# Joins of the folded weights on VectorE without the one-element writes between their additions

**Profiler page.** One profiled execution on the slowest core, in us unless ns is written; L12 is line 12 of the kernel. 1 busy time (PEld: TensorE's weight loads), 2 busy tenths in 40 slices (PEclk: granted clock), 3 DMA queues, 4 the chain that ended last, 5 costly groups with the idle time before them and its releaser, 6 DMA issues.

```text
span 158.3 us, 3204 instructions
## 1 busy us (share of the span) xinstructions
PE 140.4 (89%) x1134; PEld 128.6 (81%) x1134; DVE 110.5 (70%) x557; ACT 96.3 (61%) x189; POOL 93.8 (59%) x100
## 2 busy tenths in 40 slices
PE   0999996809859578999999999999999999999995
PEld 0979773309859467999899999899999989999993
DVE  7483999999999999999029999605999560408000
ACT  8551799973747539256776857666695676660022
POOL 4777787777777777777777777777777200000000
PEclk9999999995999959699999999999999999999999
DMA  1999610001111001000111101011111000000000
GB/s 15 389 403 397 224 22 12 12 15 15 15 12 18 11 15 12 12 17 12 12 17 15 14 15 17 8 15 19 13 12 12 12 0 0 6 0 0 0 4 0
DMA packets 5052, 7.20 MB, mean 45 GB/s; under 512 B 1974, under 2 KB 3594, under 8 KB 4908
## 3 DMA queue, kind: packets, MB, share of 16 engines
q1 hardware_dynamic: 2060, 5.47, 9.3%
q0 software_dynamic: 2976, 1.53, 6.8%
HBM read 6.99 MB, written 0.00 MB: 44 GB/s over the span
## 4 chain that ended last, share of the span: by engine, by line
PE 58%; DVE 22%; issue 6%; ACT 5%; DMA 5%; POOL 4%
PE ring L717 24%; PE z_ps L734 20%; PE h_ps L775 5%; DVE pairs L483 4%; POOL emb L299 4%; DMA emb<-in_tbl,idx 4%; ACT diag L319 3%; PE h_ps L766 3%; DVE embT L466 3%; DVE w12t L554 2%; PE h_ps L727 2%; PE z_ps L751 2%; DVE own_w L503 2%; DVE own_w L515 1%; DVE kept L455 1%
## 5 line engine op out<-in xcount | busy, mean ns | idle before, releaser
L299 POOL DMA_INDIRECT emb<-in_tbl,idx x93 | 93.0, 1000 | 29.2 <-issue 28.0
L717 PE MATMUL ring<-diag,pairs 128*96 128x108 f32 (+1 forms) x512 | 51.7, 263 | 4.7 <-ACT diag L319 4.7
L717 PEld LDWEIGHTS ring<-diag,pairs 128*96 128x96 f32 (+1 forms) x512 | 50.4, 174 | 6.5 <-issue 5.1
L483 DVE TENSOR_TENSOR pairs<-embT 128x192 f32<-128x192 f32 (+12 forms) x104 | 36.0, 379 | 14.5 <-PE ring L717 14.0
L342 ACT COPY room_t<-ring 96x432 f32<-96x432 f32 (+1 forms) x64 | 33.1, 517 | 19.3 <-PE ring L717 19.3
L319 ACT COPY diag<-embT 32x224 f32<-32x224 f32 (+3 forms) x56 | 33.2, 593 | 1.6 <-DVE embT L466 0.7
L734 PE MATMUL z_ps<-room_t,w 124*128 124x128 f32 (+7 forms) x256 | 31.9, 285 | 0.0
L734 PEld LDWEIGHTS z_ps<-room_t,w 124*128 124x128 f32 (+7 forms) x256 | 30.8, 200 | 0.5
L466 DVE STREAM_TRANSPOSE embT<-emb 128x32 f32<-128x32 f32 x104 | 20.7, 225 | 5.1 <-DMA emb<-in_tbl,idx 4.9
L707 PE MATMUL ring<-w1f,room_t 128*128 128x352 f32 x52 | 16.4, 463 | 1.6 <-ACT F L324 1.6
L324 ACT COPY F<-ring 128x352 f32<-128x352 f32 x26 | 11.0, 457 | 8.1 <-PE ring L707 6.4
(11 more groups left out here) (68 smaller groups left out, 120.3 us busy)
## 6 DMA issues: line engine op xcount, KB each, us to landing
room_t<-in_w SPq DMA_DIRECT2D x6, 256.0 KB, 5.5
emb<-in_tbl,idx POOLq DMA_INDIRECT x93, 2.4
top<-in_top SPq DMA_DIRECT2D x1, 1026.5 KB, 12.9
w<-in_small SPq DMA_DIRECT2D x1, 896.0 KB, 5.1
w<-in_small SPq DMA_DIRECT2D x1, 640.0 KB, 6.8
wz_nat<-in_wz SPq DMA_DIRECT2D x1, 640.0 KB, 8.2
w_nat<-in_w SPq DMA_DIRECT2D x1, 352.0 KB, 3.1
room_t<-in_w SPq DMA_DIRECT2D x1, 128.0 KB, 7.4
```

Source lines behind the costliest of these rows:

```text
L299: nc.gpsimd.indirect_dma_start(emb[b % 2][:, f, :], None, tables[f], bass.IndirectOffsetOnAxis(ap=idx[:, b, f:f + 1], axis=0)).then_inc(s_ ...
L483: last = nc.vector.tensor_tensor(pairs[c][:, :, tri(j):tri(j + 1)], embT[b % 2][:, :, f0:f + 1], embT[b % 2][:, :, f:f + 1].to_broadcast([ ...
L717: last = nc.tensor.matmul(ring[n % RING][0:ROWS_OF[c], i * WIDE:(i + 1) * WIDE], pairs[c][:, r, :], diag[:, r, :, :], start=True, stop=True)
```

**Timings so far.**

- time, median of 3 runs: 161.91 us (159.49 to 162.08)
- time of the profiled execution: 160.23 us
- its span: 158.3 us
- its granted TensorE clock, mean: 0.967

**Computes.**

```python
def _cin_layer(x_prev, x0, W, b):
    return jnp.einsum('bik,bjk,hij->bhk', x_prev, x0, W) + b[None, :, None]

e = jnp.stack([tbl_f[ids[:, f]] for f in range(26)], axis=1)      # 512 x 26 x 32
x1 = _cin_layer(e, e, W1, b1)                                       # W1: 128 x 26 x 26
x2 = _cin_layer(x1, e, W2, b2)                                      # W2: 128 x 128 x 26
z = jnp.sum(jnp.concatenate([x1, x2], axis=1), axis=-1)             # 512 x 256
h = jnp.concatenate([z, dense_ctx], axis=1)
h = jnp.maximum(h @ W_top1 + b_top1, 0.0)
h = jnp.maximum(h @ W_top2 + b_top2, 0.0)
y = h @ W_top3
```

**Change tried.** The three loops of the joins that called `breathe` after every odd `j` no longer call it. The calls between the multiplications stay.

```diff
@@ own_third
                     third = F_own(c, slice(0, j), slice(j, HALF), j)
                     last = nc.vector.tensor_tensor(rows, rows, third.rearrange(swap), ALU.add)
-                    if j % 2:
-                        breathe()
                 return last
```

**Predicted.** VectorE was taken to bound the kernel from about 34 to 56.4 us, then TensorE. From the median of 161.91 us, 1.3 us for the removed writes came off: 160.6 us, range 158.4 to 162.4 us.

**Outcome.** Slower: a run takes 0.73% more time than it did.

The changed kernel is slower by 0.7%: the ratio to the kernel before is 1.0073, with a 95% interval of 1.0046 to 1.0101 (20 runs each, medians 161.47 us and 160.74 us). Over all 20 runs each the means are 160.95 us and 161.74 us, a ratio of 1.0049. The profiled execution took 161.44 us, its span is 159.6 us (158.3 us before), its mean granted clock 0.957 (0.967).

A forecast was written before the change was run, and what follows sets the result against it.

The forecast's parts named there:

- VectorE bounds the kernel through the joins: From about 34 to 56.4 us VectorE's unbroken chain was taken as the bound, then TensorE's, so earlier joins help.
- Each write costs 20 to 59 ns: In the three join loops, 36 removed writes were to save 0.7 to 2.1 us, likeliest 1.3 us.
- The argument from the overlapping records: In the joins, a pair's records sum to 0.66 us but 0.57 us pass, so writes may cost under 59 ns.
- GpSimd may be held up: Beside the joins, gathers of 1.0 us each might be delayed by a never-pausing VectorE; lateness in block 1 costs nothing.
- The strongest way to the other side: Last block's gathers late, TensorE waits, clock falls: some 3 us lost; slower by over 2% had chance 0.04.
- The clock: At the first weighing, 5.40 us against 3.77 us later; less TensorE idling may return part of 1.6 us; nothing added.

**Why the prediction was wrong.**

The main cause of the loss is GpSimd. The removed writes were the only instructions without two inputs inside long runs of additions on VectorE. Without them three gathers took 2.23, 2.76 and 2.54 us instead of 0.94 us (2.2 to 2.8 us in the traces of all four kernels without the writes, at most 1.21 us in the three with all of them), the last of the 93 gathers started 3.85 us later (126.71 us against 122.86 us), and the last block's products could not start before about 130.5 us, where they had started at 129.21 us. With three of the 36 writes put back, one in each such run, the gathers took 1.0 to 1.7 us and the kernel 159.52 us (four runs), at a ratio of 0.9896 to the kernel before, against 1.0073 for the change. With unread matmuls in TensorE's idle time, which evened out the clock, the kernel without the writes took 161.75 us and the kernel with them 160.05 us. A longer stretch at TensorE's low clock is a second cause, which came with the change and is not explained by these runs.

Point by point:

- *VectorE bounds the kernel through the joins, and an earlier end is passed on to TensorE.* Right: the joins ended 0.6 us earlier, and TensorE started the second transposes at 55.77 us instead of 56.38 us. But it reached only as far as the first weighing.
- *Each write costs 20 to 59 ns, 1.3 us in all.* Mis-sized. From the first transpose of block 1 to TensorE's second transposes 21.93 us passed before (34.45 to 56.38 us) and 21.41 us after (34.36 to 55.77 us): 0.52 us for 36 writes, 14 ns each. The other traces agree: from that transpose to the end of the joins three kernels with all 36 writes took 21.95 to 22.00 us and four without them 21.40 to 21.47 us. The argument from the overlapping records was right and should have been taken to its end. With 0.5 us the expected gain was below what a second effect could cancel.
- *GpSimd may be held up, but the gathers of block 1 run well ahead of their transposes, so a little lateness costs nothing.* This is the step that failed. It looked at the block being gathered beside the joins. GpSimd's queue of 93 gathers never waits for anything but its own 0.3 us of issue after its start, so a delay in block 1 is not made up and arrives at the last block. There the kernel before already had VectorE waiting 1.67 us for a gather (at 125.55 us), and its last piece of the diagonal tile was ready at 128.10 us for products that started at 129.21 us: 1.1 us of slack. The 3.85 us of delay made that piece 2.35 us later, ready at 130.45 us, and the products started at 130.55 us. The margin had to be read at the end of the queue.
- *The strongest way to the other side is that the gathers come late in the last block.* The mechanism named there is the one that struck. It was given 3 us and little chance, against a gain of 1.3 us; the profile shows a start 1.34 us later, net of the gain of 0.6 us in the joins.
- *The clock: a shorter idle time may give back part of 1.6 us, or the drop may fall elsewhere; nothing added.* In the profiled run the drop cost more: the granted clock from 55.7 to 70 us was 0.64 instead of 0.76 and the first weighing took 6.64 us instead of 5.40 us. This hides the gathers' part in that one trace, as the clock's path put ScalarE's spread to 130.39 us, within 0.2 us of where the gathers put the start. The runs separate them. With TensorE's idle time filled by unread matmuls the mean clock was 0.968 or more in nine of ten runs and the changed kernel still took 161.75 us, with TensorE idle 1.65 us before the last block; with four of the last block's gathers left out as well it took 159.14 us. With the same filling the kernel before took 160.05 us. With the four gathers left out alone the changed kernel took 158.52 to 159.64 us in the three runs with a mean clock of 0.968 or more and 159.85 to 161.60 us in the seven with less, while the kernel before did not move (a ratio of 1.0022).
- *How the two causes meet.* In 45 further runs of the kernel before, the two groups of times are two ranges of the clock: 28 runs with a mean of 0.967 or more took 160.05 us in the median, 17 with 0.957 or less took 162.16 us. The changed kernel took the same at either, 161.41 us in six runs and 161.47 us in 14. So where the clock is high, the late gathers cost about 1.4 us, and where it is low, they hide behind it and the shorter joins may even gain. The change also brought the low clock more often, in 14 of 20 runs against 17 of 45, and with the four gathers left out in seven of ten against three of ten. Why it did stays open: it came in none of the four runs with three writes put back, which are too few to say whether the held gathers had a part in it. With the idle time filled it came in one run of ten in either kernel, and the change still cost 1.4% by the ratios.

The Trainium skill says in "SBUF — State Buffer", section "Who interferes with whom", that a VectorE instruction with two SBUF inputs contends with a GpSimd instruction that reads SBUF, and that one with at most one such input, outside certain fast modes, does not. These traces agree in what ends the wait: the held gathers end 0.9 to 1.0 us after the first copy, transpose or one-element write behind the additions. They agree less in what begins it: one gather, at 40.61 us in the changed kernel, started in the middle of seven such additions and took 1.02 us, and why it was not held is open. In its section "SBUF: two separate sides" the same page says that whichever starts first has the shared pair of ports "for the whole instruction". Here the measurement goes further and decides: one addition in these runs is recorded with at most 0.45 us, but the gather of 2.76 us, which took 1.8 us longer than an undisturbed one, started at 51.03 us, near the start of a run of seven, and was held until the run ended at 52.88 us, so across several of them in a row.

**What to carry to other kernels.**

An instruction that looks idle can be the gap through which another engine works: before removing or adding one inside a run of VectorE instructions with two SBUF inputs, look at what GpSimd does beside it. Such an instruction need not come after every second addition. Here runs of up to 1.5 us did no visible harm, gathers were held in those of 2.1 to 2.8 us, and one write inside each of these three did nearly what 36 had done: the last gather started at 123.41 us, against 122.86 us with all 36 and 126.71 us with none. The slack of an engine that works through a queue without waiting is not at the place of the delay but at the end of its queue; read there who waits for its last item. And where two chains end within 0.2 us of each other, one trace cannot say which cost the time: relieve each alone, and then both.

**What the runs showed of the hardware.**

A one-element write between additions, recorded with 59 ns, lengthened the joins by 14 ns on average. Unbroken additions with two inputs held an indirect gather on GpSimd to as much as 2.76 us instead of 0.94 us, across the borders of the single instructions, and with one such write between them the gather was done 0.9 us after it. Gathers beside shorter unbroken runs (0.85 to 1.54 us) took 0.94 to 1.25 us; whether the length of the run or that of its additions decides is not shown.

The granted clock of TensorE fell to its lower level, 1.2 GHz, at the end of the joins or behind it in seven of the eight profiled executions. Where it fell decides its price: on the first weighing it made 6.64 us, and in one case 6.91 us, of what takes 3.77 us at 2.4 GHz. Eight unread matmuls in the idle 2.5 us kept it at 1.00 in one execution and let it fall for about 3 and 7 us in two others (0.88 and 0.76 on average from 55.7 to 70 us), so filling the idle time helped, but is no guarantee.
